# Two attention layers on one core: one fold per block, a join of two score copies, another split of one subtraction, and output tiles ahead of a stage

## The edit

Two running maxima are kept where there were three. At the start of the second group one maximum joins the copies of the first two tiles, and at the block's end one fold is left of two. In the fourth group VectorE subtracts on 304 of 384 columns and GpSimd on 80. The turned denominators lie in three low banks, and TensorE waits for two of the three copies of a group ahead of turning and spreading them. The first four output tiles of the next stage are computed in the last steps of the attention stage, with one PSUM allocation for all stages. The embedding table is not built any more: q and k get the row part and the column part in two additions per tile, and TensorE has its bank back after the first. Weights of q and k are loaded apart, x in halves.

```diff
-SHIFT_DVE = 208
+XH = 2
+SHIFT_DVE = [208, 208, 208, 304, 208, 208]
+OUT_AHEAD = {(0, 2): (0,), (0, 3): (1,), (2, 2): (2,), (2, 3): (3,)}
...
             def maximum(t, par, s):
-                r = run[s % 3]
+                r = run[s % 2]
                 dve.wait_ge(scored, scored_count(slot(t, s)))
-                if s < 6:
-                    dve.wait_ge(copied, slot(t, s - 3))
-                    if not before(t, 1):
-                        dve.wait_ge(folded, 2 * t)
-                    other = prob[par][:, :, s - 3, :]
+                if s == 3:
+                    dve.wait_ge(copied, slot(t, 2))
+                    other = prob[par][:, :, 2, :]
                 else:
-                    dve.wait_ge(maxed, maxed_count(t, s - 3))
+                    dve.wait_ge(maxed, maxed_count(t, s - 2))
                     other = r[:, :, :]
+            def join_copies(t, par):
+                dve.wait_ge(copied, slot(t, 1))
+                if not before(t, 1):
+                    dve.wait_ge(folded, t)
+                nc.vector.tensor_tensor(run[0][:, :, :], prob[par][:, :, 0, :], prob[par][:, :, 1, :], ALU.max)\
+                    .then_inc(maxed, 1)
             def fold_slots(t):
...
                 nc.vector.tensor_tensor(fold[:, :, :], run[0][:, :, :], run[1][:, :, :], ALU.max).then_inc(folded, 1)
-                dve.wait_ge(folded, 2 * t + 1)
-                nc.vector.tensor_tensor(fold[:, :, :], fold[:, :, :], run[2][:, :, :], ALU.max).then_inc(folded, 1)
...
                     if c == DEN_TURN_AT and not before(t, 3) and live(t - 3):
-                        bank_free(t, c, 2)
+                        bank_free(t, c, 1)
                         turn_den(t - 3)
                     if c == DEN_SPREAD_AT and not before(t, 3) and live(t - 3):
-                        bank_free(t, c, 2)
+                        bank_free(t, c, 1)
                         spread_den(t - 3)
...
+            def first_out_tiles(tiles):
+                pe.wait_ge(ahead["w_in"], 16)
+                pe.wait_ge(ahead["att_in"], 16)
+                for m in tiles:
+                    w = [ahead["w"][:, c, m * P:(m + 1) * P] for c in range(CT)]
+                    out_projection(nc, psum[:, m, 0:CH], w, ahead["att"]).then_inc(ahead["out_mm"], 1)
...
                     if live(tv):
                         weigh(tv, pv, cv)
+                    if not live(t) and (t - NB, c) in OUT_AHEAD:
+                        bank_free(t, c, 2)
+                        first_out_tiles(OUT_AHEAD[t - NB, c])
+                    if live(tv):
                         add_keys(tv, pv, cv)
...
-                            nc.vector.tensor_tensor(qk[half][:, mt, :], qk_bank(m), emb_of(i, m), ALU.add)\
-                                .then_inc(qk_out, 1)
+                            nc.vector.tensor_tensor(image(qk[half][:, mt, :]), image(qk_bank(m)), emb_rows(i, m),
+                                                    ALU.add).then_inc(qk_read, 1)
+                            if m > 0:
+                                add_cols(i, m - 1)
...
+                for h in range(XH):
+                    tokens = slice(b * HW + h * HW // XH, b * HW + (h + 1) * HW // XH)
+                    sp.dma_start(gn["x"][:, c, tokens], x_d[c * P:(c + 1) * P, tokens]).then_inc(gn["x_in"][n][h], 16)
```

More of the change, by code:

```diff
@@ L53, in norm_buffers @@
         gn[name + "_sem"] = ctx.enter_context(nc.semaphore(name))
-    gn["x_in"] = [ctx.enter_context(nc.semaphore(f"x_in{n}")) for n in range(N)]
+    gn["x_in"] = [[ctx.enter_context(nc.semaphore(f"x_in{n}_{h}")) for h in range(XH)] for n in range(N)]
     return gn
@@ L60, in norm_part @@
     b, c = divmod(n, CT)
-    if j == 0:
-        dve.wait_ge(gn["x_in"][n], 16)
+    if j % (JB // XH) == 0:
+        dve.wait_ge(gn["x_in"][n][j * XH // JB], 16)
     nc.vector.bn_stats(gn["stats"][:, n, j, :], gn["x"][:, c, b * HW + j * CH:b * HW + (j + 1) * CH])\
@@ L140, in load_x @@
                 b, c = divmod(n, CT)
-                sp.dma_start(gn["x"][:, c, b * HW:(b + 1) * HW],
-                             x_d[c * P:(c + 1) * P, b * HW:(b + 1) * HW]).then_inc(gn["x_in"][n], 16)
+                for h in range(XH):
+                    tokens = slice(b * HW + h * HW // XH, b * HW + (h + 1) * HW // XH)
+                    sp.dma_start(gn["x"][:, c, tokens], x_d[c * P:(c + 1) * P, tokens]).then_inc(gn["x_in"][n][h], 16)
             for n in range(CT):
@@ L196, in qkv_stage @@
         qk_out = sem("qk_out")
+        qk_read = sem("qk_read") if emb else qk_out
         v_done = sem("v_done")
@@ L201, in qkv_stage @@
         emb_mm, emb_copied = sem("emb_mm"), sem("emb_copied")
-        emb_dve, emb_pool = sem("emb_dve"), sem("emb_pool")
         block = ctx.enter_context(nc.Block())
@@ L223, in pairs_of_chunks, with image, emb_rows, emb_cols @@
             pair(NCH // 2 - 1, True)
[L225 to L229, removed]
+        def image(x):
+            return x.rearrange("p (h w) -> p h w", w=SIDE)
+        def emb_rows(i, m):
+            return bufs["emb_parts"][:, m, bass.ds(i % JB * (CH // SIDE), CH // SIDE)].unsqueeze(2)\
+                .broadcast_to([P, CH // SIDE, SIDE])
+        def emb_cols(m):
+            return bufs["emb_parts"][:, m, SIDE:2 * SIDE].unsqueeze(1).broadcast_to([P, CH // SIDE, SIDE])
         @block.sync
@@ L285, in out_tiles @@
                     out_projection(nc, out_bank(m), w, att[p]).then_inc(out_mm, 1)
+            if out_proj:
+                pe.wait_ge(w_in[out_proj["w_at"]], 16)
+                pe.sem_inc(out_mm, CT)
             if emb:
@@ L293, in _ @@
                 mm.then_inc(emb_mm, 1)
[L294 to L297, removed]
             def pair(it, last):
@@ L303, in pair @@
                     for m in range(MT):
+                        if is_block(i, 0) and m % CT == 0:
+                            pe.wait_ge(w_in[qkv["w_at"][m // CT]], 16)
                         if m >= 4:
-                            pe.wait_ge(qk_out, MT * i + m - 3)
+                            pe.wait_ge(qk_read, MT * i + m - 3)
                         elif m == 0 and not is_block(i, 0):
-                            pe.wait_ge(qk_out, MT * i)
+                            pe.wait_ge(qk_read, MT * i)
                         for c in range(CT):
@@ L356, in _ @@
                 pairs_of_chunks(act, pair)
[L358 to L363, removed]
         @block.vector
@@ L375, in input_chunk @@
                     if out_proj:
-                        dve.wait_ge(out_mm, CT * i + c + 1)
-                        d = nc.vector.scalar_tensor_tensor(out=xc[p][:, c, :], in0=out_bank(c),
+                        if is_block(i, 0):
+                            dve.wait_ge(out_proj["early"]["out_mm"], c + 1)
+                        else:
+                            dve.wait_ge(out_mm, CT * i + c + 1)
+                        d = nc.vector.scalar_tensor_tensor(out=xc[p][:, c, :],
+                                                           in0=psum[:, c, 0:CH] if is_block(i, 0) else out_bank(c),
                                                            scalar=out_proj["bias"][:, c:c + 1], in1=res[p][:, c, :],
@@ L384, in input_chunk, with add_cols @@
                     d.then_inc(xc_ready, 1)
+            def add_cols(i, m):
+                half, mt = divmod(m, CT)
+                dve.wait_ge(qk_read, MT * i + m + 1)
+                nc.vector.tensor_tensor(image(qk[half][:, mt, :]), image(qk[half][:, mt, :]), emb_cols(m), ALU.add)\
+                    .then_inc(qk_out, 1)
+            input_chunk(0, 0)
             if emb:
                 dve.wait_ge(emb_copied, 1)
[L388 to L393, removed]
             def pair(it, last):
@@ L400, in pair @@
                         if emb:
-                            if is_block(i, 0):
-                                dve.wait_ge((emb_dve, emb_pool)[m % 2], m // 2 + 1)
-                            elif mt == 0:
+                            if mt == 0 and not is_block(i, 0):
                                 dve.wait_ge((q_stored, k_stored)[half], 16 * i)
                             dve.wait_ge(qk_mm, MT * i + m + 1)
-                            nc.vector.tensor_tensor(qk[half][:, mt, :], qk_bank(m), emb_of(i, m), ALU.add)\
-                                .then_inc(qk_out, 1)
+                            nc.vector.tensor_tensor(image(qk[half][:, mt, :]), image(qk_bank(m)), emb_rows(i, m),
+                                                    ALU.add).then_inc(qk_read, 1)
+                            if m > 0:
+                                add_cols(i, m - 1)
+                            if m == MT - 1:
+                                add_cols(i, m)
                         if norm and is_block(i, 1):
@@ L427, in pair @@
                         d.then_inc(v_done, 1)
-            def emb_of(i, m):
-                return bufs["emb_table"][:, m, bass.ds(i % JB * CH, CH)]
             pairs_of_chunks(dve, pair)
@@ L483, in pair @@
```

(78 more changed lines are left out.)

## The computation

```
# x: (2, 512, 48, 48) f32; 8 heads of 64; n = 2304 tokens per image
# layer 0
xn = group_norm(x, 32 groups) * gn_w + gn_b
q, k, v = 1x1 conv of xn with qkv_w (+ qkv_b)
a = softmax(q^T (k / 8)) applied to v
x = proj_w a + proj_b + x
# layer 1
emb = fixed row and column embedding, 64 channels
q, k = concat(x, emb) @ Wq, Wk;   v = x @ Wv
o = softmax(q k^T / 8) v
x = o @ Wout + bout + x
```

## Where the time went without the edit

| | |
|---|---|
| time, median of 3 runs (lowest to highest) | 4220.55 us (4219.03 to 4221.05) |
| profiled execution, its own time / span | 4219.53 / 4217.8 us |
| TensorE matmul busy | 4099.4 us, 97% |
| VectorE busy | 3278.0 us, 78% |
| ScalarE busy | 2763.7 us, 66% |
| GpSimd busy | 1773.6 us, 42% |
| VectorE busy from 3000 to 4000 us (attention 1) | 982.04 us |
| TensorE busy from 3000 to 4000 us | 990.59 us |

### Its profile

How to read it: one execution, slowest core, us unless ns; L and a number is a source line. 1 busy time by engine, 2 the same in 40 slices (tenths; PEclk the granted TensorE clock), 3 DMA queues, 4 the chain that set the end, 5 groups by cost and what they waited for, 6 DMA issues and landing times. The chain is left out here.

```text
span 4217.8 us, 88347 instructions
## 1 busy us (share of the span) xinstructions
PE 4099.4 (97%) x30024; PEld 1901.6 (45%) x30024; DVE 3278.0 (78%) x4032; ACT 2763.7 (66%) x3557; POOL 1773.6 (42%) x572
## 2 busy tenths in 40 slices
PE   7999999999999999998999989999999999999989
PEld 4554344444444444444555544444444444444445
DVE  3111999999999999997322239999999999999962
ACT  1112888888888888886000018888888888888840
POOL 0000455555555555553100005555555555555520
PEclk9999999999999999999999999999999999999999
DMA  4112000101000000011333220101000000000116
GB/s 176 75 75 94 10 27 19 37 13 32 20 28 22 22 23 26 26 49 51 118 102 127 97 95 9 31 20 32 19 28 24 22 22 26 24 21 30 42 47 215
DMA packets 157932, 208.41 MB, mean 49 GB/s; under 512 B 9008, under 2 KB 144304, under 8 KB 156848
## 3 DMA queue, kind: packets, MB, share of 16 engines
q1 hardware_dynamic: 137712, 179.28, 12.9%
q10 hardware_dynamic: 20160, 28.32, 1.8%
HBM read 113.19 MB, written 94.37 MB: 49 GB/s over the span
## 5 line engine op out<-in xcount | busy, mean ns | idle before, releaser
L589 POOL TENSOR_TENSOR prob<-prob,mx 128x1056 f32<-128x1056 f32 x564 | 1752.6, 3107 | 2237.0 <-DVE prob L589 2237.0
L753 ACT ACTIVATE prob<-psum_att 128x768 f32<-128x768 f32 x1728 | 1353.9, 822 | 938.6 <-PE psum_att L684 535.4
L684 PE MATMUL psum_att<-qst,kst 64*128 64x384 f32 x6912 | 1286.2, 504 | 30.3 <-DMA kst<-qk_scratch 17.8
L769 ACT ACTIVATE prob<-prob 128x1152 f32<-128x1152 f32 x1152 | 1292.9, 1175 | 16.5 <-POOL prob L589 14.5
L695 PE MATMUL psum_att<-prob,vst 128*32 128x384 f32 x13824 | 1239.3, 490 | 0.4 <-issue 0.4
L856 DVE TENSOR_TENSOR run<-psum_att,run 128x768 f32<-128x768 f32 x1152 | 1057.8, 947 | 24.3 <-PE psum_att L684 23.1
L589 DVE TENSOR_TENSOR prob<-prob,mx 128x1248 f32<-128x1248 f32 (+1 forms) x576 | 972.1, 1688 | 0.0
L684 PEld LDWEIGHTS psum_att<-qst,kst 64*128 64x128 f32 x6912 | 621.9, 187 | 575.2 <-issue 174.2
L695 PEld LDWEIGHTS psum_att<-prob,vst 128*32 128x32 f32 x13824 | 393.7, 109 | 718.4 <-issue 529.1
L870 DVE TENSOR_TENSOR two_tiles<-prob 128x768 f32<-128x768 f32 x564 | 534.4, 948 | 0.0
L309 PE MATMUL psum<-xc_l,wq 128*128 128x384 f32 x1536 | 504.0, 489 | 9.9 <-DVE qk_l L406 4.8
(11 more groups left out here) (56 smaller groups left out, 1690.9 us busy)
## 6 DMA issues: line engine op xcount, KB each, us to landing
qk_scratch<-qk_l SPq DMA_DIRECT2D x48, 768.0 KB, 3.5
v_scratch<-vo_l SPq DMA_DIRECT2D x24, 768.0 KB, 3.5
qst<-qk_scratch SPq DMA_DIRECT2D x96, 192.0 KB, 2.4
kst<-qk_scratch SPq DMA_DIRECT2D x96, 192.0 KB, 2.4
vst<-v_scratch SPq DMA_DIRECT2D x96, 192.0 KB, 2.5
att_scratch<-ob ACTq DMA_DIRECT2D x96, 192.0 KB, 1.9
attc_l<-att_scratch SPq DMA_DIRECT2D x24, 768.0 KB, 5.4
x_sb<-in_x SPq DMA_DIRECT2D x8, 1152.0 KB, 14.0
```

Source lines behind the costliest of these rows:

```text
L589: return engine.tensor_tensor(x, x, m, ALU.subtract)
L684: mm = nc.tensor.matmul(psum[:, 2 * k + e, 0:CH], kst[rows, (3 * c + k) * P:(3 * c + k + 1) * P], qst[par][rows, :], start=True, stop=True ...
L753: nc.scalar.activation(prob[par][:, :, s, :], s_banks(k)[:, :, 0:CH], ACT.Copy).then_inc(copied, 1)
L769: nc.scalar.activation(x, x, ACT.Exp, scale=SCALE).then_inc(exp_done, 1)
```

## On the chip

Run time went up by 1.4%.

| | before | after |
|---|---|---|
| median time | 4220.8 us | 4279.73 us |
| ratio, 95% interval | | 1.0139 (1.0122 to 1.0157) |
| profiled execution, own time / span | 4219.53 / 4217.8 us | 4276.38 / 4274.6 us |
| one block in attention 1, fold to fold | 32.28 us | 33.09 us |
| first to last score, attention 0 / 1 | 1528.2 / 1525.8 us | 1564.1 / 1564.4 us |

The kernel became 59 us slower by the medians; the two profiled executions lie 57 us apart. In these the two attention stages grew by 74.5 us, and everything outside them shrank by 17.7 us: 0.8 before the first score, 12.8 from the last score of attention 0 to the first of attention 1, and 4.1 at the end.

A forecast was written before the change was run, and what follows sets the result against it. VectorE and TensorE, nearly tied, were taken to set the pace, then TensorE alone. 4220.5 - 41 (attention) - 18 (outside it) = about 4161 us, 8 times in 10 between 4135 and 4192.

The forecast's parts named there:

- the join gives back the fold, seventeen maxima either way: VectorE, each attention block: adding the join offsets the fold removed, leaving the count of maxima at seventeen.
- the subtraction of 2.71 us: VectorE's subtraction after the fourth group's, starting amid GpSimd's part: 2.71 us instead of 1.45, ending 1.3 us after GpSimd.
- VectorE's need: VectorE's work per attention block, forecast to fall below 31.5 us, from a block of 32.28 us.
- gets 1.26 back: Fourth group: VectorE pays about 0.6 us for 96 more columns and regains 1.26 us on its next subtraction.
- TensorE sets the pace: Attention blocks: TensorE alone limits, losing a 0.22 us wait ahead of the broadcast and a little more; 0.43 us a block.
- The forecast for the two attention stages: Both attention stages: 0.43 us saved a block, 96 times, 41 us in all.
- the denominators' new banks and shorter wait: TensorE, ahead of the spread denominators in each attention block: perhaps 0.15 us less waiting.
- what lies outside the attention stages: Output tiles moved into the drain (5 us at each of two places), embedding waits and halves of x: about 18 us.
- The waits for the embedding table: Between attention and the next stage: a 4.76 us wait and 2.4 us of the same kind behind it go.
- The way to the other side: VectorE's subtraction stays slow for a reason other than overlap, extra 0.6 us a block paid: about 4260 us; slower 0.04.
- GpSimd's small part: Fourth group, GpSimd's 80 columns: about 1.4 us (3.10 x 480/1056), done before VectorE's next subtraction starts.

## Afterwards

### Why the prediction was wrong

The forecast was 4161 us and the measured time 4279.7.

The main cause of the measured outcome is the join of two score copies. It was put where GpSimd is subtracting, and it stands still until GpSimd is done: 3.19 us a block instead of 0.95. With the join moved behind the three maxima of its group, and as many instructions of the same sizes, the kernel took 4171.5 us against 4279.7. With GpSimd's part of the group that meets the join shortened from 3.09 to 1.87 us the join fell to 1.97 us and the kernel to 4223.1, though VectorE had more columns to subtract.

Point by point:

- The step that failed: "the join gives back the fold, seventeen maxima either way", which put the exchange of a fold for the join at nothing. The count is right and the price is not. A fold took 0.96 us at a block's end; the join has the same size and the same two SBUF inputs, and took 2.2 us more. The rows of before held the evidence: the subtraction of 2.71 us that ended 1.3 us after GpSimd's part was read as a standstill, and then used only for that one instruction. Which other instruction would now start beside GpSimd was not asked. GpSimd's part ran until 3345.11 and the join had started at 3342.73: 2.4 us of standing still, and 0.81 us more for the join's own work. Of the 2.2 us a block, 1.2 lengthened the block (33.09 us against 31.88 with the join moved); most of the rest took the place of the 0.95 us that VectorE then waits for TensorE. VectorE's need, which was to fall below 31.5 us a block, was 33.0 (997.9 of 1000 us busy, at 33.09 us a block).
- Wrong as well: that the wider split of the fourth group "gets 1.26 back" at a price of 0.6 us, since VectorE's sum of work was taken to set the pace together with TensorE's. The standstill did vanish, but in the kernel before it cost next to nothing. With the split alone on the kernel before, VectorE's busy time fell from 982 to 948 us of 1000, and the kernel became 54 us slower (4273.7 against 4219.4). The block grew by 0.58 us, close to the 0.60 us that the split adds to the subtraction between the folds and the reduction. So what set the pace before was a chain: folds, fourth group's subtraction, reduction, copies, broadcast. Its links were not tried one by one. With the join moved, the even split took 4164.3 us and the wide one 4171.5, so the split gained nothing there. Only where the join stands still does it pay: without it the changed kernel took 4339.6 us.
- Right, but only visible once the join is moved: with the fold gone from the block's end TensorE sets the pace, busy 997 us of 1000. The forecast for the two attention stages was 41 us; with the join moved they are 31.8 us shorter, with the even split as well 38.4. Not all of it is the fold's. The prediction put perhaps 0.15 us a block on the denominators' new banks and shorter wait. Two kernels that have two folds and the wide split, one with these edits and one without, differ by 0.16 us a block in the attention stages; no run has the edits alone. That the forecast of 4161 us lies near the 4164.3 us of the kernel with the join moved and an even split is in part luck, as the prediction had counted on the wide split for it.
- Right in total: what lies outside the attention stages was to give 18 us and gave 17.7. The waits for the embedding table are gone, and TensorE goes from the 16 embedding matmuls straight to q, with 1.40 us of waiting for its weights.
- The way to the other side that was named, the extra 0.6 us paid in full because the subtraction stays slow, would give 4260 us. It was not what happened: that subtraction came down to 1.47 us as forecast.
- GpSimd's small part was forecast at 1.4 us, scaled from 3.10, and took 1.86. It changed nothing in the outcome, as it still ended where the next subtraction of VectorE kept its 1.47 us; the reason is in the last section.

The Trainium skill, page "SBUF — State Buffer", section "SBUF: two separate sides", says that an instruction of VectorE with two SBUF inputs and one of GpSimd that reads SBUF exclude each other for their whole length, and that whichever starts first goes first. The trace agrees with it: the addition of two tiles starts at 3341.86, 0.16 us ahead of GpSimd, and keeps its 0.95 us, while the join, the next instruction, stands still; the maximum with one input in PSUM keeps 944 ns beside GpSimd.

### What to carry to other kernels

Before an instruction with two SBUF inputs is moved on VectorE, lay GpSimd's timeline beside the new place: the same instruction was 0.95 us or 3.19 us here, and the order within one group decided over 108 us. A long instruction is a cost only if no longer chain runs beside it; take it away alone, as with the split on the kernel before, before its difference is counted as gain. When two engines are nearly always busy, look for the chain that goes from one to the other, since shortening either one's sum of work may move nothing.

### What the runs showed of the hardware

- A standstill of this kind is inside the recorded length and not in the idle time before it. It was the same in three kernels: the join ended 0.81 to 0.83 us after GpSimd's part, near its full pace of 0.87 us, as though it had done next to nothing before.
- GpSimd's record holds standing still too. In steady attention its part took 3.09 us for 1056 elements and 1.86 us for 480, and in the steady block both parts started while VectorE's addition of two tiles had 0.71 us to go, by the addition's pace of 0.87 us. At the end of attention 0 of the kernel before, GpSimd started when only 0.30 us of the addition were left (1951.48 + 0.87 - 1952.05), and the same 1056 elements took 2.68 us:

```profile
1951.48 0.95 DVE L870 TENSOR_TENSOR two_tiles<-prob 128x768 f32<-128x768 f32 x1
```

```profile
1952.05 2.68 POOL L589 TENSOR_TENSOR prob<-prob,mx 128x1056 f32<-128x1056 f32 x1 [1.81 <-DVE prob L589]
```

Without that rest of the addition the 1056 elements come to 2.38 us both times, and the 480 elements to 1.15 us. From these, an estimate for GpSimd alone is 2.25 to 2.4 us per 1000 elements, with little that does not shrink. The prediction scaled the whole record of 3.10 us, the standing still with it, and so had the small part too short.
